# Two tiles of ctx and the weights in one transfer, the second x tile in another, and its normalizing earlier on VectorE

## The chip, the cores and the metric

The kernel runs on 8 NeuronCores of one Trainium2 chip. Each core takes 4 of the 32 batches and works alone; nothing is exchanged between cores. The metric is the device time of the slowest core in microseconds. A core has five engines with queues of their own: TensorE (PE; its weight loads are PEld), VectorE (DVE), ScalarE (ACT), GpSimd (POOL) and SyncE (SP). Transfers between DRAM and the on-chip memory are issued from the queues of SP and ACT and are carried by 16 DMA engines.

## The reference, cut to what matters

```python
def _layernorm(x, axis=-1, eps=1e-05):
    m = jnp.mean(x, axis=axis, keepdims=True)
    v = jnp.var(x, axis=axis, keepdims=True)
    return (x - m) / jnp.sqrt(v + eps)

def _L0_xattn_ref(pcd_up, pcd_down, Wq, Wk, Wv, Wskip):
    q = einsum('oc,bcn->bon', Wq, pcd_up);  k = einsum('oc,bcm->bom', Wk, pcd_down);  v = einsum('oc,bcm->bom', Wv, pcd_down)
    attention = softmax(einsum('bcn,bcm->bnm', q, k) / sqrt(C), axis=-1)
    return einsum('oc,bcn->bon', Wskip, pcd_up) + einsum('bnm,bcm->bcn', attention, v)

def _L0_ffn_ref(x, A, B, Wr):          # rows xf of x; K=64 experts of rank 16, top 16 with a softmax as gates
    top_vals, top_idx = top_k(xf @ Wr.T, 16)
    G = zeros.at[rows, top_idx].set(softmax(top_vals))
    return 2.0 * einsum('nkr,kdr->nd', einsum('nd,krd->nkr', xf, A) * G[:, :, None], B)

x = x + tanh(g_xattn) * _L0_xattn_ref(_layernorm(x), ctx_1024, Wq, Wk, Wv, Wskip)
x = x + tanh(g_ffn) * _L0_ffn_ref(_layernorm(x), A, B, Wr)
```

x is (32, 64, 512) and ctx_1024 is (32, 64, 128), all in float32.

## The kernel before, in words

A core's 4 batches of 64 channels make 2 tiles of 128 partitions by 512 columns. The attention is computed tile by tile. Tile 0 is normalized (`statistics`, `mean`, a power on GpSimd in `deviation_x`, `normalize`), and its energies against ctx come from TensorE in 4 units of 128 columns (`energies_first`, line 748). For each unit VectorE takes the row maxima (`largest`, line 526), ScalarE the exponentials with their row sums (`exps`, line 363), VectorE the reciprocals of the sums (`reciprocals`, line 538), and GpSimd, mostly, the division (`divide`). TensorE turns the probabilities round and multiplies them by the values. Tile 1 follows with `energies_last` and the same steps. Then come the second layer norm, the scores, the choice of the top 16 experts and the two large products of the feed-forward part with the weights a and b, each split into a high and a low half.

Instead of q and k apart, the kernel multiplies Wk and Wq with each other (line 920), scales the product on ScalarE (`qk_product`), and multiplies it with each tile of ctx (line 929); the result meets the normalized x in the energies. The values (`value`, line 735) use ctx a second time.

The order on every engine is written out by hand, one instruction behind another, and each waits for named semaphores. An instruction that waits therefore holds everything behind it on its engine. Between its real matmuls TensorE runs small ones without use (`keep_busy`, line 914): 28 at the start, then 8, 14 and so on at fixed places of the order.

The transfers before the change: SP issues qkc (Wq, Wk and ctx of tile 0, 128 rows of 1 KB), ctx of tile 1 (rows of 0.5 KB), the second half of x of tile 1 (rows of 1 KB), vs (the weights of values and skip with the gates), and then a, wr and b. ACT issues the first half of x of tile 0, its second half, and the first half of x of tile 1, and then loads its function table. `statistics(0)` on VectorE waits for each half of tile 0 in turn. TensorE's matmul on ctx of tile 1 has a wait of its own (`ctx_in`).

On VectorE the steps stand in this order before the change: statistics, mean and the two pieces of normalizing of tile 0; the maximum of unit 0 of tile 0; both statistics of tile 1; the maximum of unit 1; the mean of tile 1; the maximum of unit 2, the reciprocal of unit 0, the maximum of unit 3; the two pieces of normalizing of tile 1; the reciprocals of units 1 to 3; the maxima of tile 1. On ScalarE the exponentials of unit 0 are followed by the skip weights (`make_skip_w`, which needs vs), the exponentials of units 1 to 3, the copy of the values (`copy_v`), one division (`divide_by_act`) and the exponentials of tile 1. GpSimd's first division waits for both pieces of normalizing of tile 1 (`xn_made[1]` at 2). TensorE's `energies_last(0)` waits for the first piece, `energies_last(1)` for the second.

Of the kernel before, what the change touches and what calls it, by code (L numbers as in the profile page):

```python
# [13 lines left out]
P = 128  # L14
# [10 lines left out]
def build_program(batches, C, N, M, K, RANK):  # L25
# [12 lines left out]
    def dram(name, shape, kind="ExternalInput"):  # L38
        return nc.dram_tensor(name, shape, F32, kind=kind).ap()

    x_d = dram("x", [TILES, P, N])
    ctx_d = dram("ctx", [P, M])
    qkc_d = dram("qkc", [P, 2 * C + M])
    vs_d = dram("vs", [P, 2 * P + 2])
    wr_d = dram("wr", [P, CHUNKS, K])
    a_d = dram("a", [GROUPS, P, CHUNKS, 2 * P])
# [7 lines left out]
    def sb(name, shape, dt=F32, offset=0):  # L54
        nonlocal used
        gap = (offset - used) % LINE
        if gap:
            stack.enter_context(nc.sbuf_tensor(f"gap_before_{name}", [P, gap // 4], F32))
        size = 4 * int(np.prod(shape[1:]))
        used += gap + -(-size // 32) * 32  # L60
        return stack.enter_context(nc.sbuf_tensor(name, shape, dt))
# [4 lines left out]
    def sem(name):  # L66
        return stack.enter_context(nc.semaphore(name))

    def sems(name, count=TILES):
        return [sem(f"{name}{n}") for n in range(count)]  # L70


    qkc = sb("qkc_sb", [P, 2 * C + M])
    wq, wk = (qkc[:, n * C:(n + 1) * C] for n in range(2))
    ctx_last = sb("ctx_sb", [P, M])
    ctx = [qkc[:, 2 * C:2 * C + M], ctx_last[:]]
    vs = sb("vs_sb", [P, 2 * P + 2])
    wv_bd, ws_bd = (vs[:, n * P:(n + 1) * P] for n in range(2))
    g_both = vs[:, 2 * P:2 * P + 2]
# [96 lines left out]


    x0_in = sems("x0_in", 2)
    x1_in = sems("x1_in", 2)
    ctx_in = sem("ctx_in")  # L180
    qk_in = sem("qk_in")
    vs_in = sem("vs_in")
    wr_in = sem("wr_in")
# [67 lines left out]
    with stack, nc.Block() as block:  # L251

        @block.sync
        def _(sp):
            sp.dma_start(qkc[:], qkc_d).then_inc(qk_in, 16)
            sp.dma_start(ctx_last[:], ctx_d).then_inc(ctx_in, 16)
            sp.dma_start(x[1][:, N // 2:N], x_d[1, :, N // 2:N]).then_inc(x1_in[1], 16)
            sp.dma_start(vs[:], vs_d).then_inc(vs_in, 16)
            for s in range(2):
                chunks = slice(s * HALVES, (s + 1) * HALVES)  # L260
                sp.dma_start(a_raw[:, 0, chunks], a_d[0, :, chunks]).then_inc(a0_in[s], 16)
            sp.dma_start(wr_raw[:], wr_d).then_inc(wr_in, 16)
            for g in range(1, GROUPS):
                sp.dma_start(a_raw[:, g], a_d[g]).then_inc(a_in[g], 16)
            for g in range(GROUPS):
                sp.dma_start(b_raw[:, 2 * g:2 * g + 2], b_d[g]).then_inc(b_in[g], 16)

            for t in range(TILES):
                for n in range(2):
                    cols = slice(n * N // 2, (n + 1) * N // 2)  # L270
                    sp.wait_ge(result_made[t], n + 1)
                    sp.dma_start(out_d[t, :, cols], result[t][:, cols]).then_inc(stored, 16)
            sp.wait_ge(stored, 16 * 2 * TILES)
# [64 lines left out]
        def _(act):  # L338
            act.dma_start(x[0][:, 0:N // 2], x_d[0, :, 0:N // 2]).then_inc(x0_in[0], 16)
            act.dma_start(x[0][:, N // 2:N], x_d[0, :, N // 2:N]).then_inc(x0_in[1], 16)  # L340
            act.dma_start(x[1][:, 0:N // 2], x_d[1, :, 0:N // 2]).then_inc(x1_in[0], 16)
            nc.scalar.activation(table_warm[:], nc.const_aps.tensor(0.0, (P, 1), F32), ACT.Exp)

            def split_a(g):
# [157 lines left out]
        def _(dve):  # L502
# [1 line left out]
            for n in range(COLUMNS_COPIED):  # L504
                nc.vector.tensor_copy(copied_zero[:, n:n + 1], nc.const_aps.tensor(0.0, (P, 1), F32))

            def statistics(t):

                for s in range(2):
                    dve.wait_ge((x0_in if t == 0 else x1_in)[s], 16)  # L510
                    nc.vector.bn_stats(stats[t][:, s, :], x[t][:, s * N // 2:(s + 1) * N // 2]).then_inc(ln1_step[t], 1)

            def mean(t):

# [5 lines left out]
            def normalize(t, cols=slice(0, N)):  # L520
                dve.wait_ge(rstd_made[t], 1)
                nc.vector.tensor_scalar(xn[t][:, cols], x[t][:, cols], mean_var[t][:, 0:1], rstd[t][:], ALU.subtract, ALU.mult).then_inc(xn_made[t], 1)
# [13 lines left out]
            def reciprocals(t, u):  # L536
                dve.wait_ge(exp_made[t], u + 1)
                nc.vector.reciprocal(unit(prob_rec[t], t, u), ps_e[t][u][:, 2 * M:2 * M + 2]).then_inc(rec_made[t], 1)  # L538
# [118 lines left out]
                nc.vector.tensor_tensor(result[t][:, cols], ps_out[t][n], signed_x1[t][:, cols],  # L657
                                        ALU.add if x1_sign[t][n] > 0 else ALU.subtract).then_inc(result_made[t], 1)

            statistics(0)  # L660
            mean(0)
            normalize(0, slice(0, P))
            normalize(0, slice(P, N))
            largest(0, 0)
            statistics(1)
            largest(0, 1)
            mean(1)
            largest(0, 2)
            reciprocals(0, 0)
            largest(0, 3)  # L670
            normalize(1, slice(0, P))
            normalize(1, slice(P, N))
            reciprocals(0, 1)
            reciprocals(0, 2)
            reciprocals(0, 3)
# [49 lines left out]
        def _(pe):  # L725
# [196 lines left out]
            keep_busy(8, bank[7])  # L922
            pe.wait_ge(qk_made, 1)
            for t in range(TILES):
                if t == 1:
                    pe.wait_ge(ctx_in, 16)
                for b in range(2):
                    own = slice(b * C, (b + 1) * C)
                    w = nc.tensor.matmul(ps_g[t][own, 0:M], qk_product[own, :], ctx[t][own, :], start=True, stop=True)
                w.then_inc(g_made[t], 1)  # L930
# [106 lines left out]
```

## Time and profile before

| what | value |
|---|---|
| runs | median 49.24 us of 3, 48.9 to 50.13 |
| profiled execution | 48.77 us, with a span of 47.2 us on its slowest core (core 4); 1.57 us lie outside the span |
| spans of the cores | 46.8 to 47.2 us |
| busy share of the span | PE 91%, PEld 79%, DVE 62%, ACT 58%, POOL 41% |
| chain that ended last | PE 76%, DMA 8%, DVE 4%, issue 3%, POOL 1% |

The span runs from the first to the last instruction of a core. The busy shares are averages over the whole span; the stage that the change touches is the first quarter of it, and there the engines depend on each other far more than later. In the rows below times are microseconds from the start of the span of the core named, core 4 where none is. "PE bank L748" is TensorE writing a bank at line 748 of the kernel; "[0.53 <-PE bank L748]" says that the engine stood idle for 0.53 us before it, until TensorE's line 748 had finished; x2 says how many instructions a row merges.

### The profile page before, as it was taken

Reading aid. Unit: us, or ns where it says so; the run is one execution under the profiler, and the core shown is the slowest. Engines: PE = TensorE matmul, PEld = TensorE weight load, DVE = VectorE, ACT = ScalarE, POOL = GpSimd, SP = SyncE. Lnnn points to the kernel's source line nnn. Section 1 sums busy time; section 2 is a strip of 40 time slices with the busy share of each in tenths; the row PEclk is TensorE's granted clock in tenths of the full one; section 3 lists DMA queues with packets and bytes.
Section 4 is the critical chain, followed back from the end, with each engine's and each line's share of the span. In section 5 each row is a group of like instructions: output and inputs, shape, how many; then the busy total and the mean of one; then the engine's idle time right before and its main releaser. Section 6 shows DMA issues by size and latency. Waiting matters only on the chain.

```text
span 47.2 us, 1212 instructions; the slowest of 8 cores (46.8 to 47.2 us)
## 1 busy us (share of the span) xinstructions
PE 43.1 (91%) x339; PEld 37.3 (79%) x339; DVE 29.1 (62%) x105; ACT 27.2 (58%) x78; POOL 19.3 (41%) x30
## 2 busy tenths in 40 slices
PE   0999998999999999899999999999999999999700
PEld 0997886887876555679999999999888779999500
DVE  0803425998699754995879995999998406030120
ACT  0093160599999979789999999699942000000000
POOL 2300040031959497082589999303998000000000
PEclk9999999999999999999999999999999999999999
DMA  0389878999999999720000000000000000412003
GB/s 0 27 252 207 151 173 286 301 308 371 364 288 330 312 330 302 260 121 28 3 0 0 14 0 0 0 0 0 7 0 7 0 14 0 174 49 105 6 4 107
DMA packets 3031, 5.79 MB, mean 123 GB/s; under 512 B 336, under 2 KB 1872, under 8 KB 3024
## 3 DMA queue, kind: packets, MB, share of 16 engines
q1 hardware_dynamic: 2592, 5.31, 36.0%
q10 hardware_dynamic: 432, 0.39, 2.9%
q8 instruction: 3, 0.05, 0.4%
q14 instruction: 4, 0.03, 0.2%
HBM read 5.18 MB, written 0.52 MB: 121 GB/s over the span
## 4 chain that ended last, share of the span: by engine, by line
PE 76%; DMA 8%; DVE 4%; issue 3%; POOL 1%; ACTq 1%; DVEq 0%; POOLq 0%
PE bank L875 8%; DMA x_sb<-x 8%; PE bank L889 8%; PE bank L880 8%; PE bank L729 8%; PE bank L730 8%; PE bank L728 8%; PE bank L774 5%; PE bank L748 4%; PE bank L818 4%; PE bank L788 3%; PE bank L762 2%; PE bank L845 2%; PE bank L827 2%; PE bank L806 2%
## 5 line engine op out<-in xcount | busy, mean ns | idle before, releaser
L914 PE MATMUL bank<-const-bfloat16-1.0 128*128 128x128 bf16 x67 | 6.7, 269 | 1.1 <-PEq L36 1.1
L728 PE MATMUL bank<-b_hi,hgt_hi 128*128 128x256 f32 (+1 forms) x24 | 7.6, 316 | 0.0
L729 PE MATMUL bank<-b_lo,hgt_hi 128*128 128x256 f32 (+1 forms) x24 | 7.6, 316 | 0.0
L730 PE MATMUL bank<-b_hi,hgt_lo 128*128 128x256 f32 (+1 forms) x24 | 7.6, 316 | 0.0
L914 PEld LDWEIGHTS bank<-const-bfloat16-1.0 128*128 128x128 bf16 x67 | 5.7, 123 | 1.5 <-issue 1.2
L363 ACT ACTIVATE prob<-bank,minus_max 128x128 f32<-128x128 f32 x16 | 5.2, 402 | 1.6 <-DVE minus_max L526 1.6
L657 DVE TENSOR_TENSOR result<-bank,signed_x 128x256 f32<-128x256 f32 x4 | 1.6, 423 | 6.4 <-PE bank L730 6.4
L303 POOL TENSOR_TENSOR a_lo<-a_raw,a_hi 128x512 fp32r<-128x512 f32 x4 | 5.1, 1292 | 0.0
L307 POOL TENSOR_TENSOR b_lo<-b_raw,b_hi 128x512 fp32r<-128x512 f32 x3 | 3.8, 1295 | 2.7 <-ACT b_hi L357 2.7
L730 PEld LDWEIGHTS bank<-b_hi,hgt_lo 128*128 128x128 f32 x24 | 4.5, 188 | 0.4
L728 PEld LDWEIGHTS bank<-b_hi,hgt_hi 128*128 128x128 f32 x24 | 4.5, 188 | 0.4
L729 PEld LDWEIGHTS bank<-b_lo,hgt_hi 128*128 128x128 f32 x24 | 4.5, 188 | 0.4
L889 PE MATMUL bank<-xft_hi,a_lo 128*128 128x256 f32 x32 | 4.7, 282 | 0.0
L875 PE MATMUL bank<-xft_hi,a_hi 128*128 128x256 f32 x32 | 4.7, 282 | 0.0
L880 PE MATMUL bank<-xft_lo,a_hi 128*128 128x256 f32 x32 | 4.5, 282 | 0.0
L286 POOL TENSOR_TENSOR rstd<-mean_var,minus_half 128x1 f32<-128x1 f32 x2 | 1.1, 550 | 7.8 <-DVE mean_var L518 7.8
L296 POOL TENSOR_TENSOR prob_n<-prob,prob_rec 128x256 f32<-128x256 f32 x6 | 3.6, 613 | 1.6 <-DVE prob_rec L538 1.5
L875 PEld LDWEIGHTS bank<-xft_hi,a_hi 128*128 128x128 f32 x32 | 4.1, 188 | 0.2 <-issue 0.2
L357 ACT ACTIVATE b_hi<-b_raw 128x1024 fp32r<-128x1024 f32 x4 | 4.2, 1049 | 0.0
L889 PEld LDWEIGHTS bank<-xft_hi,a_lo 128*128 128x128 f32 x32 | 4.1, 188 | 0.0
L880 PEld LDWEIGHTS bank<-xft_lo,a_hi 128*128 128x128 f32 x32 | 4.0, 188 | 0.0
L312 POOL TENSOR_TENSOR a_lo<-a_raw,a_hi 128x512 fp32r<-128x512 f32 x2 | 2.6, 1284 | 2.4 <-DVE xf L569 1.7
(105 smaller groups left out, 85.7 us busy)
## 6 DMA issues: line engine op xcount, KB each, us to landing
b_raw<-b SPq DMA_DIRECT2D x4, 512.0 KB, 13.1
a_raw<-a SPq DMA_DIRECT2D x3, 512.0 KB, 9.8
a_raw<-a SPq DMA_DIRECT2D x2, 256.0 KB, 8.3
out<-result SPq DMA_DIRECT2D x4, 128.0 KB, 1.8
x_sb<-x ACTq DMA_DIRECT2D x3, 128.0 KB, 3.8
vs_sb<-vs SPq DMA_DIRECT2D x1, 129.0 KB, 5.6
qkc_sb<-qkc SPq DMA_DIRECT2D x1, 128.0 KB, 2.9
x_sb<-x SPq DMA_DIRECT2D x1, 128.0 KB, 5.6
```

The lines of the kernel that those rows point to most:

```text
L296: nc.gpsimd.tensor_tensor(unit(prob_n[t], t, u), unit(prob[t], t, u), unit(prob_rec[t], t, u).unsqueeze(2).to_broadcast([P, 2, M]), ALU.mu ...
L303: nc.gpsimd.tensor_tensor(a_lo[:, g, chunks], a_raw[:, g, chunks], a_hi[:, g, chunks].bitcast(F32), ALU.subtract).then_inc(a_lo_made, 1)
L307: nc.gpsimd.tensor_tensor(b_lo[:, j], b_raw[:, j], b_hi[:, j].bitcast(F32), ALU.subtract).then_inc(b_lo_made, 1)
L357: nc.scalar.activation(b_hi[:, own], b_raw[:, own], ACT.Copy).then_inc(b_hi_made, 1)
L363: w = nc.scalar.activation(unit(prob[t], t, u)[:, i], ps_e[t][u][:, i * M:(i + 1) * M], ACT.Exp, bias=unit(minus_max[t], t, u)[:, i:i + 1] ...
L728: nc.tensor.matmul(dst, hi_l, hi_r, start=start, stop=False)
L729: nc.tensor.matmul(dst, hi_l, lo_r, start=False, stop=False)
L730: return nc.tensor.matmul(dst, lo_l, hi_r, start=False, stop=stop)
L875: nc.tensor.matmul(dst, a_hi[:, g, c, own], xft_hi[:, c], start=n == 0 and c == 0, stop=False)
L880: nc.tensor.matmul(dst, a_hi[:, g, c, own], xft_lo[:, c], start=False, stop=False)
L889: w = nc.tensor.matmul(dst, a_lo[:, g, c, own], xft_hi[:, c], start=False, stop=n == 1 and c == CHUNKS - 1)
L914: nc.tensor.matmul(unused[:, 0:P], ones, ones, start=True, stop=True)
```

## The change

ctx of tile 1 joins qkc, which becomes 128 rows of 1.5 KB; its own transfer, tile, semaphore and wait go. The two transfers of x of tile 1, one from ACT and one from SP, become one of 128 rows of 2 KB, which SP issues second, behind qkc, with one semaphore. On VectorE `statistics` takes one half per call. The first half's statistics of tile 1 move ahead of the maximum of unit 0; the mean of tile 1 moves ahead of the maximum of unit 1; the first piece of normalizing of tile 1 moves ahead of the reciprocal of unit 0, and the second ahead of the maximum of unit 3.

```diff
-    ctx_d = dram("ctx", [P, M])
-    qkc_d = dram("qkc", [P, 2 * C + M])
+    qkc_d = dram("qkc", [P, 2 * C + 2 * M])
...
-    qkc = sb("qkc_sb", [P, 2 * C + M])
+    qkc = sb("qkc_sb", [P, 2 * C + 2 * M])
     wq, wk = (qkc[:, n * C:(n + 1) * C] for n in range(2))
-    ctx_last = sb("ctx_sb", [P, M])
-    ctx = [qkc[:, 2 * C:2 * C + M], ctx_last[:]]
+    ctx = [qkc[:, 2 * C + t * M:2 * C + (t + 1) * M] for t in range(TILES)]
...
             sp.dma_start(qkc[:], qkc_d).then_inc(qk_in, 16)
-            sp.dma_start(ctx_last[:], ctx_d).then_inc(ctx_in, 16)
-            sp.dma_start(x[1][:, N // 2:N], x_d[1, :, N // 2:N]).then_inc(x1_in[1], 16)
+            sp.dma_start(x[1][:, 0:N], x_d[1]).then_inc(x1_in, 16)
             sp.dma_start(vs[:], vs_d).then_inc(vs_in, 16)
...
             act.dma_start(x[0][:, N // 2:N], x_d[0, :, N // 2:N]).then_inc(x0_in[1], 16)
-            act.dma_start(x[1][:, 0:N // 2], x_d[1, :, 0:N // 2]).then_inc(x1_in[0], 16)
...
-            def statistics(t):
-
-                for s in range(2):
-                    dve.wait_ge((x0_in if t == 0 else x1_in)[s], 16)
-                    nc.vector.bn_stats(stats[t][:, s, :], x[t][:, s * N // 2:(s + 1) * N // 2]).then_inc(ln1_step[t], 1)
+            def statistics(t, s):
+
+                if t == 0:
+                    dve.wait_ge(x0_in[s], 16)
+                elif s == 0:
+                    dve.wait_ge(x1_in, 16)
+                nc.vector.bn_stats(stats[t][:, s, :], x[t][:, s * N // 2:(s + 1) * N // 2]).then_inc(ln1_step[t], 1)
...
-            statistics(0)
+            statistics(0, 0)
+            statistics(0, 1)
             mean(0)
             normalize(0, slice(0, P))
             normalize(0, slice(P, N))
+            statistics(1, 0)
             largest(0, 0)
-            statistics(1)
+            statistics(1, 1)
+            mean(1)
             largest(0, 1)
-            mean(1)
             largest(0, 2)
+            normalize(1, slice(0, P))
             reciprocals(0, 0)
+            normalize(1, slice(P, N))
             largest(0, 3)
-            normalize(1, slice(0, P))
-            normalize(1, slice(P, N))
             reciprocals(0, 1)
...
             for t in range(TILES):
-                if t == 1:
-                    pe.wait_ge(ctx_in, 16)
                 for b in range(2):
```

## Rows read from the trace of the kernel before

**Rows 1.** Chain of work that ended last: start us, us, what.
```profile
1.06 0.41 ACTq L339
1.50 3.80 DMA x_sb<-x
...
7.48 1.97 PE bank L748 x8
```

**Rows 2.** Timeline of VectorE, cores 4 (two rows), 3 and 6: start us, us, what.
```profile
5.39 0.43 DVE L511 BATCH_NORM_STATS2 stats<-x_sb 128x6 f32<-128x256 f32 x1 [0.70 <-DMA x_sb<-x]
8.26 0.42 DVE L526 TENSOR_REDUCE minus_max<-bank 128x2 f32<-128x256 f32 x1 [0.53 <-PE bank L748]
...
7.89 0.42 DVE L526 TENSOR_REDUCE minus_max<-bank 128x2 f32<-128x256 f32 x1 [0.79 <-PE bank L748]
...
7.88 0.42 DVE L526 TENSOR_REDUCE minus_max<-bank 128x2 f32<-128x256 f32 x1 [0.53 <-PE bank L748]
```

**Rows 3.** Spans and granted clocks of the cores.
```profile
core 6: 46.8 us, clock 1.000
```

**Rows 4.** Timeline of ScalarE, the first exponential and that of unit 3.
```profile
8.78 0.37 ACT L363 ACTIVATE prob<-bank,minus_max 128x128 f32<-128x128 f32 x1 [1.61 <-DVE minus_max L526]
...
11.22 0.42 ACT L363 ACTIVATE prob<-bank,minus_max 128x128 f32<-128x128 f32 x1
```

**Rows 5.** Busy tenths of ScalarE in 40 slices of the span.
```profile
ACT  0093160599999979789999999699942000000000
```

**Rows 6.** DMA queue of ACT: packets, MB, share of 16 engines.
```profile
q10 hardware_dynamic: 432, 0.39, 2.9%
```

**Rows 7.** Timeline, issues of transfers on the queues of SP and ACT.
```profile
1.06 0.38 SPq L255 DMA_DIRECT2D qkc_sb<-qkc  x1
...
1.49 0.42 SPq L256 DMA_DIRECT2D ctx_sb<-ctx  x1
...
1.99 0.45 ACTq L341 DMA_DIRECT2D x_sb<-x  x1
```

**Rows 8.** Transfers from issue to landing; the last line is of the four of x.
```profile
qkc_sb<-qkc SPq DMA_DIRECT2D x1, 128.0 KB, 2.9
...
ctx_sb<-ctx SPq DMA_DIRECT2D x1, 64.0 KB, 3.6
...
DMA to landing us min/median/max: 3.1/4.7/5.7
```

**Rows 9.** Timeline of TensorE, the fillers ahead of the first energies.
```profile
6.35 0.99 PE L914 MATMUL bank<-const-bfloat16-1.0 128*128 128x128 bf16 x14
```

**Rows 10.** Half a microsecond: busy per engine, PEclk, DMA share, GB/s.
```profile
5.00:5.50 0.50, 0.50 (x6) 0.35 (x4) 0.11 (x1) 0.00 (x0) 0.00 (x0) 1.00 0.71 99
```

**Rows 11.** Timeline of VectorE behind the first maximum, and GpSimd's power for tile 1.
```profile
8.60 0.74 DVE L511 BATCH_NORM_STATS2 stats<-x_sb 128x6 f32<-128x256 f32 x2
...
9.26 0.41 DVE L526 TENSOR_REDUCE minus_max<-bank 128x2 f32<-128x256 f32 x1
...
9.58 0.14 DVE L516 TENSOR_SCALAR stats<-stats 128x1 f32<-128x1 f32 x1
...
9.83 0.21 DVE L518 BATCH_NORM_AGGREGATE mean_var<-stats 128x2 f32<-128x12 f32 x1
9.96 0.40 DVE L526 TENSOR_REDUCE minus_max<-bank 128x2 f32<-128x256 f32 x1
...
10.18 0.55 POOL L286 TENSOR_TENSOR rstd<-mean_var,minus_half 128x1 f32<-128x1 f32 x1 [3.30 <-DVE mean_var L518]
...
10.35 0.40 DVE L526 TENSOR_REDUCE minus_max<-bank 128x2 f32<-128x256 f32 x1
10.85 0.73 DVE L522 TENSOR_SCALAR xn<-x_sb,mean_var,rstd 128x128 f32<-128x128 f32 x2
...
11.11 0.47 DVE L522 TENSOR_SCALAR xn<-x_sb,mean_var,rstd 128x384 f32<-128x384 f32 x1
...
11.50 0.23 DVE L538 RECIPROCAL prob_rec<-bank 128x2 f32<-128x2 f32 x2
```

More of the change, by code:

```diff
@@ L178, in build_program @@
     x0_in = sems("x0_in", 2)
-    x1_in = sems("x1_in", 2)
-    ctx_in = sem("ctx_in")
+    x1_in = sem("x1_in")
     qk_in = sem("qk_in")
@@ L1029 @@
             "x": np.ascontiguousarray(x[own].reshape(tiles, P, N)),
-            "ctx": np.ascontiguousarray(ctx[own].reshape(tiles, P, M)[1]),
-            "qkc": np.ascontiguousarray(np.concatenate([qk, ctx[own].reshape(tiles, P, M)[0]], axis=1)),
+            "qkc": np.ascontiguousarray(np.concatenate([qk, *ctx[own].reshape(tiles, P, M)], axis=1)),
             "vs": vs, "wr": wr, "a": a, "b": b,
```

## The prediction

> **What bounds the kernel now.** I read the chain of waits first. It begins with the second half of the first x tile, which lands 3.80 us after its issue, runs through that tile's statistics, the power on GpSimd that gives its reciprocal deviation, and the first normalized columns, and enters TensorE at 7.48 us [rows 1]. From there to the end it stays on TensorE, whose matmuls and fillers stand back to back, so the chain alone does not say which engine sets the pace.
>
> For that I set cores side by side. VectorE's first row maximum `largest(0, 0)` starts at 8.26 us on core 4, at 7.89 on core 3 and at 7.88 on core 6 [rows 2]. Core 4 spans 47.2 us, so 38.9 us follow the maximum there; core 6 spans 46.8 us [rows 3], and 38.9 us follow there too. What shifts that maximum therefore shifts the end by as much.
>
> Then the stage after it. ScalarE takes the first exponential at 8.78 us, 0.52 after the maximum starts, and is at nine tenths or more from 9.4 to 16.5 us (slices of 1.18 us) [rows 4, 5]. In this stage ScalarE is the bound: what keeps it waiting is paid, and what merely makes its other inputs earlier is not.
>
> **The transfers.** Each transfer has 128 rows, 8 for each of 16 DMA engines. The ACT queue's three transfers of x are 384 rows of 1 KB and 48 completions, the 432 packets of [rows 6]; 2.9% of 16 engines times 47.2 us is 21.9 us, so 57 ns per row of 1 KB. I estimate other rows by size at that rate.
>
> Before, the second x half (ACT queue, issued at 1.50) shares the engines with qkc (rows of 1 KB) and with ctx (rows of 0.5 KB, issued at 1.49) [rows 7]. After, qkc has rows of 1.5 KB, and in the place of ctx stands the whole second x tile with rows of 2 KB. So per engine 8 x 0.5 KB of qkc come on top, and up to 8 x 2 KB of x stand where 8 x 0.5 KB of ctx stood. Least: the x half goes ahead of the second tile; qkc's added 4 KB equal the 4 KB of ctx that are gone, and the cost is 0. Most, as far as bytes go: all of the second tile is ahead, 16 KB more, 16 x 57 ns = 0.91 us.
>
> Which end? Of the transfers issued together, qkc lands at 1.06 + 2.9 = 3.96 us and the first x half at 1.06 + 3.1 = 4.16; ctx lands at 1.49 + 3.6 = 5.09 and the second x half at 1.50 + 3.8 = 5.30 [rows 1, 7, 8]. Neither pair is 8 x 57 = 456 ns apart, which it would be if one queue's transfer were served wholly before the other's, and the one of half the size isn't far ahead either. So I take an even share by bytes: while the half tile moves, 8 KB of the second tile move too, and the balance is 4 + 8 - 4 = 8 KB, 8 x 57 = **0.46 us**. Nothing hides it: this landing is the first link of the chain. Between 0 and 0.91 it is the value in the middle, and both ends stay for the range.
>
> qkc itself grows by 4 KB per engine, 0.23 us. What it feeds on TensorE ends with 14 fillers at 6.35 + 0.99 = 7.34 us [rows 9], 0.14 before the first energies, which now start 0.46 later; the slack of 0.60 covers 0.23. The removed wait for ctx costs and gives nothing, as ctx was in at 5.09 and TensorE's work on it stood before those 14 fillers without a gap. ACT has one issue less and SP one less ahead of vs, a, wr and b, so these start about one issue earlier (0.5 us, 1.06 to 1.49 and on [rows 7]); nobody in the chain waited for them, vs being first used on ScalarE behind the first exponentials. Cost and gain: 0.
>
> **VectorE's order.** `statistics(1, 0)` now stands before `largest(0, 0)`, so its wait for the second tile blocks the first maximum. It takes 0.33 us from start to start, and 0.09 pass from a landing to its start (5.30 to 5.39 [rows 2]), so it is free when the tile has landed 0.42 before the maximum is due at 8.26, by 7.84. Before, the later half was in at 1.99 + 5.7 = 7.69 [rows 7, 8]; after, the bytes up to and with that tile are the same, and the maximum is due 0.46 later. Cost 0, with a slack of 0.6.
>
> Behind the first maximum I lay out the new order with the start-to-start times of [rows 2, 11]: one statistics 0.34 after it at 8.60, the added constant 0.33 later at 8.93 (half of 8.60 to 9.26), the aggregate 0.25 later at 9.18 (as 9.58 to 9.83). GpSimd starts the power 0.35 after the aggregate and takes 0.55, so the second tile's deviation is there at 10.08 and the first normalizing starts 0.12 later, at 10.20. The maxima of units 1 and 2 fit ahead of it: 9.18 + 0.13 + 2 x 0.32 = 9.95. Then 0.26 for the first columns (10.85 to 11.11), 0.07 for the reciprocal (9.96 to 10.35 less a maximum's 0.32), and 0.39 for the rest of the columns (11.11 to 11.50): the maximum of unit 3 starts at 10.92, where it was 10.35. ScalarE needs 0.52 from a maximum's start to its exponential: 11.44. Before, ScalarE came to it at 11.22, from its own queue [rows 4]. So ScalarE now waits **0.22 us**, on the engine that bounds the stage. Ends: 0 if the normalizing overtakes what I laid out, 0.57 if no slack of ScalarE existed; I take 0.22, as its own row shows the slack.
>
> What the earlier normalizing gives: TensorE takes the second tile's energies behind fillers and GpSimd's first division behind the normalizing. Both may start earlier; but the second tile's first maximum stands behind the reciprocal of unit 3, which waits for ScalarE, so it gains nothing. Gain 0, and not below 0 as nothing waits for those longer.
>
> **Sum.** 0.46 + 0.22 = 0.68 us later. The profiled execution took 48.77 us, 1.57 more than its span: 49.45. The runs shown have a median of 49.24 and a lowest of 48.9, so the profiled one was quick; I set the base at 49.1, between the three, and forecast **49.8 us**, 1.1% over the median. A measurement of this kernel can tell about 2% (0.98 us) from no change, so that is "same".
>
> **Rivals.**
> *Queue order kinder than I think.* The x half passes ahead of the second tile: term one is 0 to 0.2, the ScalarE wait stays: 49.1 + 0.3 = 49.4. For it: the halves' issues are as close as 0.01 us. Against: ctx, issued in that place, landed first. Chance 0.25.
>
> *Slower: the x half is served behind the whole second tile.* Then term one is 0.91, and more: between 5.00 and 5.50 us the DMA moved only 99 GB/s, though transfers were waiting [rows 10]. Before, this lull hit the second tile, which had time; now the x half could stand in it, for another 0.5. 0.91 + 0.22 = 1.13 to 1.63: 50.2 to 50.7, say 50.4. It decides from a landing of the second x half later than 6.05 us (5.30 + 0.75, as 0.75 + 0.22 is about the 0.98). For it: in both pairs the SP transfer landed first, by 0.2. Against: only by half of what a whole transfer takes. Chance 0.25. The Trainium skill, page "DMA: Bandwidth & Descriptors", section "Queues, rings and completion order", says that each DMA engine goes round its queues packet by packet and drains a whole packet of several descriptors before it switches. By that rule the x half would come behind a whole share of the second tile, which is this rival's time and not the forecast's; the 0.2 us between the landings speaks for part of it only.
>
> *Late tile.* The second tile lands after its due time and holds the first maximum through VectorE's queue; at a landing of 9.0 us it costs 0.7 beyond the 8.30 that then counts: 50.5. For it: the lull, and 5.7 us from issue to landing before. Against: the same bytes in front, and an issue 0.47 earlier. Chance 0.07.
>
> *Faster: fewer, larger transfers land sooner.* If the cost lies in transfers and not in bytes, ctx's share goes and the x half lands up to 0.2 earlier; the fillers' end at 7.34 stops the gain at 0.14 on core 4, and on core 3, where the maximum waited 0.79 for TensorE against 0.53 elsewhere [rows 2], at about 0.37 below core 4. With ScalarE's wait gone this gives 48.73; from the quick 48.77 of the profiled execution, and with the span's outside no longer, 48.4, and 48.2 if measured some tenths low: I say 48.7. Against: ctx of 64 KB took 3.6 us and the x half of 128 KB 3.8, so they waited side by side and not in turn. Chance 0.08. The same page, section "Rules for kernel authors", advises to merge many small transfers into one large one; by that rule this rival's time would come.
>
> **How the numbers follow.** Forecast 0.35 (49.5 to 50.2), kinder order 0.25, slower queue 0.25, late tile 0.07, faster 0.08. Over 50.2: four fifths of the slower queue (0.20), most of the late tile (0.05) and an edge of the forecast (0.03), 0.28. Under 48.26: a third of the faster case, 0.03. The rest, 0.69, is within 2%. The range leaves out the outermost fifth: from 48.9, the kinder order with a quick base, to 50.6, inside the slower queue's case.
>
> **What would show it.** The second half of the first tile's statistics starts near 5.85 instead of 5.39; the first maximum near 8.7; a wait of ScalarE on VectorE's maxima besides the first, near 0.2 us; TensorE's matmuls after 21 us unchanged. If the x half lands at 5.3 or earlier, term one is wrong; if ScalarE's exponentials run on without a gap, term two is; if VectorE's statistics of the second tile wait on DMA, the late tile was the case.

## The result, and the profile after

The changed kernel takes **53.53 us** (median of 6 runs, 52.31 to 54.53), the kernel before 49.69 us beside it (6 runs, 48.9 to 50.88). The ratio is **1.0715**, with a 95% interval from 1.0606 to 1.0823. It is slower by about 7%, where 49.8 us and no measurable change were forecast. Ratios here leave out runs in which some cores were disturbed; medians hold all runs.

The profiled execution took 53.1 us. The spans and clocks of its cores:

```profile
core 0: 51.5 us, clock 0.963
core 1: 49.2 us, clock 1.000
core 2: 50.8 us, clock 0.966
...
core 5: 50.6 us, clock 0.966
...
core 7: 49.0 us, clock 1.000
```

Two things differ from [rows 3]. Every core is longer, the quickest by 2.2 us over core 6 of before. And three cores stand out, 0, 2 and 5: their mean granted clock is lower, on both dies.

The chain of waits of core 0 (start us, us, what), which answers to [rows 1]:

```profile
1.06 0.41 ACTq L335
1.51 6.89 DMA x_sb<-x
...
10.58 3.42 PE bank L747 x8
```

The second half of the first x tile, the "x half" from here on, is still the first link, but takes 6.89 us from issue to landing where it took 3.80, and the first energies take 3.42 us where they took 1.97. VectorE's timeline of the same core shows the first, and TensorE's the second:

```profile
4.34 0.43 DVE L508 BATCH_NORM_STATS2 stats<-x_sb 128x6 f32<-128x256 f32 x1 [2.14 <-DMA x_sb<-x]
8.48 0.43 DVE L508 BATCH_NORM_STATS2 stats<-x_sb 128x6 f32<-128x256 f32 x1 [3.72 <-DMA x_sb<-x]
...
11.88 0.42 DVE L523 TENSOR_REDUCE minus_max<-bank 128x2 f32<-128x256 f32 x1 [0.72 <-PE bank L747]
```

```profile
6.63 1.01 PE L913 MATMUL bank<-const-bfloat16-1.0 128*128 128x128 bf16 x14
10.58 3.42 PE L747 MATMUL bank<-g_bd,xn 128*128 128x256 f32 x8 [2.93 <-DVE xn L519]
```

The statistics of the x half start at 8.48 us; on core 4 of before it was 5.39 [rows 2]. On the eight cores they start from 6.82 to 8.48 us, median 7.46; before, from 4.76 to 5.39, median 5.18. That is a shift of 2.3 us in the middle and of 3.1 us from slowest core to slowest core, and the slowest core is what counts.

Core 0 against core 4 of before adds up as follows:

- the x half's statistics: 8.48 - 5.39 = 3.09 us;
- from there to the first energies: 2.10 us in place of 2.09, nothing;
- from the start of the energies to the first maximum: 11.88 - 10.58 = 1.30 in place of 8.26 - 7.48 = 0.78, so 0.52;
- all that follows the first maximum: 51.5 - 11.88 = 39.62 in place of 38.94, so 0.68.

The sum is 4.30 us, and the spans differ by 51.5 - 47.2 = 4.3.

**The transfers.** The second tile, issued on SyncE at 1.50, lands 6.7 us later, at 8.2; the x half lands at 8.4.

```profile
x_sb<-x SPq DMA_DIRECT2D x1, 256.0 KB, 6.7
```

The DMA between 4.5 and 6 us of core 0 (last three columns: PEclk, DMA share, GB/s), against [rows 10]:

```profile
4.50:5.00 0.50, 0.50 (x8) 0.39 (x5) 0.27 (x1) 0.22 (x1) 0.00 (x0) 1.00 0.41 41
5.00:5.50 0.50, 0.50 (x7) 0.38 (x4) 0.00 (x0) 0.01 (x1) 0.00 (x0) 1.00 0.02 6
5.50:6.00 0.50, 0.50 (x6) 0.42 (x6) 0.00 (x0) 0.00 (x0) 0.00 (x0) 1.00 0.52 129
```

For one whole microsecond almost nothing moves, with the x half, the second tile and vs still under way. Seven of the eight cores fall to 84 GB/s or less for at least half a microsecond between 4.5 and 6 us. Before, the lull stands in the same place (99 GB/s from 5.00 to 5.50 us on core 4), but there the x half was in at 5.30 [rows 1].

**TensorE's clock.** The row of the granted clock on core 0's page:

```profile
PEclk9999999955799999999999999999999999999998
```

A slice is 51.5 / 40 = 1.29 us, so the two fives cover 10.3 to 12.9 us, most of the first energies. Five tenths is the lower of the two levels, 1.2 GHz. TensorE had stood idle for 2.93 us before them. On cores 2 and 5 it was idle for 2.04 and 1.80 us, and the energies took 3.49 and 3.32 us. Core 1 was idle for 2.11 us and kept 1.97:

```profile
9.23 1.97 PE L747 MATMUL bank<-g_bd,xn 128*128 128x256 f32 x8 [2.11 <-DVE xn L519]
```

Core 4 was idle for 2.89 us and kept 1.96. So an idle time of about two microseconds can bring the fall, but its length alone does not say on which core.

### The profile page after: what moved, and what is told of

It reads as the page before. It is cut to its first block, busy times and chain, and to the rows that moved or that the text cites. A ratio compares the mean times of both kernels' runs of the same rounds, so it can differ in the third digit from the quotient of the medians.

```text
span 51.5 us, 1208 instructions; the slowest of 8 cores (49.0 to 51.5 us)
## 1 busy us (share of the span) xinstructions
PE 44.7 (87%) x339; PEld 38.5 (75%) x339; DVE 29.1 (57%) x105; ACT 27.5 (53%) x78; POOL 19.3 (38%) x30
## 3 DMA queue, kind: packets, MB, share of 16 engines
HBM read 5.18 MB, written 0.52 MB: 111 GB/s over the span
## 4 chain that ended last, share of the span: by engine, by line
PE 72%; DMA 13%; DVE 4%; issue 3%; POOL 1%; ACTq 1%; DVEq 0%; POOLq 0%
DMA x_sb<-x 13%; PE bank L874 8%; PE bank L729 7%; PE bank L728 7%; PE bank L727 7%; PE bank L879 7%; PE bank L888 7%; PE bank L747 7%; PE bank L773 4%; PE bank L817 4%; PE bank L787 3%; PE bank L761 2%; PE bank L844 2%; PE bank L826 2%; PE bank L805 2%
## 5 line engine op out<-in xcount | busy, mean ns | idle before, releaser
L747 PE MATMUL bank<-g_bd,xn 128*128 128x256 f32 x8 | 3.4, 604 | 2.9 <-DVE xn L519 2.9
L747 PEld LDWEIGHTS bank<-g_bd,xn 128*128 128x128 f32 x8 | 2.5, 329 | 3.6 <-issue 3.1
L299 POOL TENSOR_TENSOR a_lo<-a_raw,a_hi 128x512 fp32r<-128x512 f32 x4 | 5.1, 1295 | 0.0
L508 DVE BATCH_NORM_STATS2 stats<-x_sb 128x6 f32<-128x256 f32 x4 | 1.7, 422 | 5.9 <-DMA x_sb<-x 5.9
```

The lines of the kernel that those rows point to most:

```text
L299: nc.gpsimd.tensor_tensor(a_lo[:, g, chunks], a_raw[:, g, chunks], a_hi[:, g, chunks].bitcast(F32), ALU.subtract).then_inc(a_lo_made, 1)
L747: nc.tensor.matmul(ps_e[0][q][:, 0:2 * M], xn[0][:, q * P:(q + 1) * P], g_bd[:].rearrange("p b m -> p (b m)"), start=True, stop=True).then ...
```

## The experiments

In each kernel I read, core by core, when the statistics of the x half start ("x half"; where one row merges them with those of the first half, the end of the row less 0.43 us, the length of one), when the first maximum starts, and what of the span follows it ("rest"). Before, the rest is 38.75 to 39.05 us.

### Which part of the change costs

**The transfers alone:** as the changed kernel, with VectorE's order as before.

```diff
-            statistics(1, 0)
             largest(0, 0)
+            statistics(1, 0)
             statistics(1, 1)
-            mean(1)
             largest(0, 1)
+            mean(1)
...
```

> The changed kernel's transfers with VectorE's order of before. Theory A (the second half of the first x tile comes in with the whole second tile, beside which it is served, and in the lull): it still lands at 6.7 to 8.4 us, the first maximum stays at 9.7 to 12 us on the cores, and the time is the changed kernel's less about 0.4 us, some 53 us. Rival B (VectorE's new order, with its wait for the second tile ahead of the first maximum, is most of it): within 0.5 us of the kernel before, about 49.5 us.

Measured: 52.53 us (52.24 to 52.86, 4 runs) against 49.34. The x half is at 5.65 to 8.09 us, median 7.14; four cores have a clock of 0.963 to 0.967. By the medians the transfers carry 3.2 of the 3.8 us lost.

**The order alone:** as the kernel before, with VectorE's order as changed.

```diff
-            statistics(0)
+            statistics(0, 0)
+            statistics(0, 1)
             mean(0)
...
+            statistics(1, 0)
             largest(0, 0)
-            statistics(1)
+            statistics(1, 1)
+            mean(1)
...
```

> The transfers of before with the changed kernel's order on VectorE. Theory A: the second half of the first x tile lands as before, 4.7 to 5.3 us; what follows the first maximum grows from 38.9 to 39.3 us, so some 0.4 us over the kernel before, about 49.6 us, with ScalarE's exponential of unit 3 waiting 0.2 us. Rival B: some 3 us over the kernel before.

Measured: 49.55 us, ratio 1.0026 (0.9967 to 1.0086). The order costs nothing that can be measured. Its rest is 39.06 us in the mean of the cores against 38.92 before. The late tile of the rivals does show here, on four cores: the second tile's statistics hold the first maximum, as on core 5, where energies from 7.37 us would have given it at about 8.16 and it came at 8.55:

```profile
8.20 0.43 DVE L510 BATCH_NORM_STATS2 stats<-x_sb 128x6 f32<-128x256 f32 x1 [1.25 <-DMA x_sb<-x]
8.55 0.41 DVE L525 TENSOR_REDUCE minus_max<-bank 128x2 f32<-128x256 f32 x1
```

**ctx merged alone:** ctx of tile 1 inside qkc, the halves of x of tile 1 on their two queues, the order of before. SyncE's half of tile 1 then goes out at 1.50 us in ctx's place.

```diff
             sp.dma_start(qkc[:], qkc_d).then_inc(qk_in, 16)
-            sp.dma_start(ctx_last[:], ctx_d).then_inc(ctx_in, 16)
             sp.dma_start(x[1][:, N // 2:N], x_d[1, :, N // 2:N]).then_inc(x1_in[1], 16)
```

> Only ctx joins qkc; the two halves of the second x tile stay two transfers on the two queues, SP's half now second there; order of before. Theory A by bytes: beside the second half of the first tile stand rows of 1 KB and not of 2 KB, so it lands between the two kernels, at 5.4 to 6.2 us on the slowest cores, 0.3 to 1.0 us over the kernel before (49.5 to 50.2). Rival C (merging ctx, with larger rows of qkc ahead, is what costs): 52 us or more. Rival D (only the size of the second tile's rows or its arrival as one transfer counts): as before, 49.2.

Measured: 50.55 us, ratio 1.026 (1.0161 to 1.0359), between theory A and rival C. The x half is at 4.96 to 5.24 us on four cores and at 6.08 to 6.93 on the other four, with nothing between. On core 1, where it is late, the DMA's lull lies before it (43 GB/s from 5.0 to 5.5 us):

```profile
6.92 0.43 DVE L506 BATCH_NORM_STATS2 stats<-x_sb 128x6 f32<-128x256 f32 x1 [1.97 <-DMA x_sb<-x]
...
5.00:5.50 0.50, 0.50 (x6) 0.36 (x4) 0.00 (x0) 0.00 (x0) 0.00 (x0) 1.00 0.27 43
```

The x half isn't all of this loss. On cores 0 and 2 it is early, but the second tile lands late, and VectorE waits 1.56 and 1.05 us for it behind the first maximum. On core 0 (x half at 5.14 us, span 48.6) the rest is 40.59 us:

```profile
9.99 0.75 DVE L506 BATCH_NORM_STATS2 stats<-x_sb 128x6 f32<-128x256 f32 x2 [1.56 <-DMA x_sb<-x]
```

**The second tile merged alone:** ctx apart as before, the second tile in one transfer behind it.

```diff
             sp.dma_start(ctx_last[:], ctx_d).then_inc(ctx_in, 16)
-            sp.dma_start(x[1][:, N // 2:N], x_d[1, :, N // 2:N]).then_inc(x1_in[1], 16)
+            sp.dma_start(x[1][:, 0:N], x_d[1]).then_inc(x1_in, 16)
...
-            act.dma_start(x[1][:, 0:N // 2], x_d[1, :, 0:N // 2]).then_inc(x1_in[0], 16)
```

> The second x tile goes in one transfer on SyncE as in the change, but ctx of tile 1 stays a transfer of its own ahead of it, so that the tile is issued at 1.99 us in place of 1.50; VectorE's order of before. Theory, moment: at 1.5 us only the 64 KB of ctx stand beside the x half as before, its statistics start at 4.8 to 5.4 us, and the time is 49.0 to 49.7 us. Rival, form: rows of 2 KB crowd the x half out also when they come 0.5 us later; its statistics start at 6 to 8 us, and the time is 51 to 53 us.

Measured: 49.09 us, ratio 1.0024 (0.9955 to 1.0093), x half at 4.45 to 5.49 us. The slowest core's landing:

```profile
5.49 0.43 DVE L512 BATCH_NORM_STATS2 stats<-x_sb 128x6 f32<-128x256 f32 x1 [0.52 <-DMA x_sb<-x]
```

The same 256 KB with the same rows of 2 KB, issued at 1.97 us in place of 1.50, do no harm. The theory of the moment holds, that of the form falls. In this run the tile is also third in SyncE's queue, behind ctx, where it was second; no run tells the later time from the later place.

**The second tile in two transfers on one queue:** the transfers alone, with rows of 1 KB.

```diff
-            sp.dma_start(x[1][:, 0:N], x_d[1]).then_inc(x1_in, 16)
+            sp.dma_start(x[1][:, 0:N // 2], x_d[1, :, 0:N // 2]).then_inc(x1_in[0], 16)
+            sp.dma_start(x[1][:, N // 2:N], x_d[1, :, N // 2:N]).then_inc(x1_in[1], 16)
```

> The changed transfers in VectorE's order of before, but the second x tile goes as two transfers with rows of 1 KB, both on SyncE, the first at 1.50 and the second near 2.0 us. Theory, moment: 128 KB stand beside the x half at 1.5 us and 128 KB more 0.5 us later; its statistics start at 5.5 to 7.0 us, between the runs with ctx merged alone (4.5 to 6.9) and with the transfers alone (5.7 to 8.1), and the time is 50.5 to 52 us. Rival, form: without rows of 2 KB the x half is back at 4.8 to 5.4 us, and the time is 49.0 to 49.8 us.

Measured: 50.54 us, ratio 1.0293 (1.0172 to 1.0415). The x half is at 4.77 to 7.13 us, median 5.69: wider than expected at the early end, but late on three cores by about a microsecond or more, without any row of 2 KB. It costs what ctx merged alone costs, and it too has 128 KB issued beside the x half. The slowest core of the profiled run, core 2, doesn't wait for the x half: qkc lands there 3.9 us after its issue, and the energies start at 8.99 us behind the fillers. The larger qkc has a price of its own on such a core; in the changed kernel every core's energies wait for the normalized x.

### Queue, volume, or both

**Both on ScalarE's queue:** the second tile goes out behind the x half on ScalarE's queue, at 1.98 us; beside the x half SyncE issues vs (129 KB).

```diff
-            sp.dma_start(x[1][:, 0:N], x_d[1]).then_inc(x1_in, 16)
...
             act.dma_start(x[0][:, N // 2:N], x_d[0, :, N // 2:N]).then_inc(x0_in[1], 16)
+            act.dma_start(x[1][:, 0:N], x_d[1]).then_inc(x1_in, 16)
```

> As the first run here, but the whole second x tile is issued on ACT's queue behind the first tile's halves and so comes behind them in the same queue; on SP vs is second. Theory A: the first tile's second half is beside vs (rows of 1 KB) and lands at 5.2 to 6.0 us; the time is 49.2 to 50.2 us, the gain against the first run 3 us. Rival E (it is the lull at 4.5 to 6 us as such, whatever is beside): it lands at 6.5 us or later all the same and the time stays over 52 us.

Measured: 51.23 us, ratio 1.0316 (1.016 to 1.0472). The x half is at 5.70 to 7.87 us, median 6.12. The time lies between the two theories. To stand first in its queue doesn't bring the x half in early.

**Queues exchanged:** the transfers alone, with the x half on SyncE and the second tile on ScalarE.

```diff
-            sp.dma_start(x[1][:, 0:N], x_d[1]).then_inc(x1_in, 16)
+            sp.dma_start(x[0][:, N // 2:N], x_d[0, :, N // 2:N]).then_inc(x0_in[1], 16)
...
-            act.dma_start(x[0][:, N // 2:N], x_d[0, :, N // 2:N]).then_inc(x0_in[1], 16)
+            act.dma_start(x[1][:, 0:N], x_d[1]).then_inc(x1_in, 16)
```

> The changed transfers in the order of VectorE of before, with two of them exchanged between the queues: the second half of the first x tile (x half) goes on SyncE's queue behind qkc, the whole second x tile on ScalarE's queue behind the first half. The same bytes go out at the same times. Theory, order of the queues: each DMA engine empties what SyncE's queue gave it before what ScalarE's gave it at the same time; then the x half lands early, its statistics start at 4.8 to 5.6 us as before, and the time is 49.3 to 50.2 us. Rival, volume: the x half is late because 512 KB more stand in flight beside it, whichever queue holds it; then its statistics start at 6.0 to 8.1 us as in the run with the transfers alone, and the time is 51.5 to 53 us.

Measured: 51.83 us (50.81 to 52.23, 4 runs) against 49.06. The x half is at 5.30 to 7.07 us, median 6.57; beside it stand the tile's 256 KB, not the 512 of the expectation. On core 5 (lines of the transfers: KB, us from issue to landing):

```profile
7.07 0.43 DVE L508 BATCH_NORM_STATS2 stats<-x_sb 128x6 f32<-128x256 f32 x1 [2.48 <-DMA x_sb<-x]
...
x_sb<-x ACTq DMA_DIRECT2D x1, 256.0 KB, 5.6
...
x_sb<-x SPq DMA_DIRECT2D x1, 128.0 KB, 5.5
```

On this core the two transfers come in together. Over the cores the x half lands 0.1 to 1.1 us ahead of the tile, where after it lands 0.1 to 0.4 behind it. The volume beside it is worth at least 1.4 us (6.57 against 5.18). Whether the order of the queues is worth the half microsecond to 7.14 is not shown: the profiled run was the quickest of its four, and two kernels further down with the changed transfers have medians of 6.89 (the same number of waits) and 7.27 (longer fillers).

Put side by side, by what is issued next to the x half on the other queue at about 1.5 us, the medians of the eight cores form a row: 64 KB (ctx), 5.18 before and 4.90 with the second tile merged alone; 128 or 129 KB, 5.66 with ctx merged alone, 5.69 with two transfers and 6.12 with vs; 256 KB, 6.57 with the queues exchanged, 7.14 with the transfers alone and 7.46 after.

**Held back:** SyncE waits until the x half is in before it issues the second tile and all behind it; otherwise the transfers alone.

```diff
             sp.dma_start(qkc[:], qkc_d).then_inc(qk_in, 16)
+            sp.wait_ge(x0_in[1], 16)
             sp.dma_start(x[1][:, 0:N], x_d[1]).then_inc(x1_in, 16)
```

> The changed kernel's transfers with VectorE's order of before, and SyncE waits for the second half of the first x tile before it issues the second tile and all that follows. Theory A (what counts is what is in flight beside that half): only qkc is beside it, it lands at 4.5 to 5.3 us on all cores, the second tile at 7 to 7.8, and the time is that of the kernel before or up to 0.4 us less, 48.9 to 49.4 us. Rival E (a lull of the transfers at 4 to 5.5 us stops whatever is in flight then): it lands at 6 us or later on some cores and the time is over 50.5 us.

Measured: 49.07 us, ratio 0.9978 (0.994 to 1.0016). The x half is at 4.37 to 4.85 us, median 4.63, and its statistics follow those of the first half without a gap (x2):

```profile
4.53 0.75 DVE L509 BATCH_NORM_STATS2 stats<-x_sb 128x6 f32<-128x256 f32 x2 [2.34 <-DMA x_sb<-x]
...
4.75 0.33 SPq L254 DMA_DIRECT2D x_sb<-x  x1
```

With nothing issued beside it the x half lands earlier than before the change, and the whole loss is gone though every later transfer starts some 3 us later. qkc has its 192 KB here too, so its size alone doesn't delay the x half. TensorE's fillers now end behind the normalizing, so the earlier landing isn't yet paid back.

**The kernel before, held back:** the same wait of SyncE ahead of vs, nothing else changed.

```diff
+            sp.wait_ge(x0_in[1], 16)
             sp.dma_start(vs[:], vs_d).then_inc(vs_in, 16)
```

> The kernel before, where SyncE waits for the second half of the first x tile before it issues vs and all that follows. Theory A: that half lands as before or up to 0.3 us sooner, the second tile clearly sooner than 7.6 us as vs, a and wr are not beside it; the time is as before, 49.2 us, up to 0.3 less. Rival E: the lull comes with the first transfers alone and the second tile lands at 7 us or later again. Rival H (holding the weights back starves a later stage): slower by 0.5 us or more, with ScalarE waiting for a or wr near 15 us.

Measured: 48.75 us, ratio 0.99 (0.9814 to 0.9986), x half at 4.46 to 5.06 us, median 4.74. Even what the kernel before issues behind the x half cost it some 0.4 us; ctx and the second tile, still beside it, cost 0.1 (4.74 against 4.63).

### The clock

**Longer fillers:** the changed kernel with 38 fillers in place of 14 ahead of the first energies.

```diff
-            keep_busy(14, bank[7])
+            keep_busy(38, bank[7])
```

> The changed kernel with 38 fillers in place of 14 ahead of the first energies, some 1.7 us more of busy TensorE (24 x 71 ns). Theory F (the second half of what was lost is TensorE's clock, which falls on those cores where TensorE stands idle ahead of the first energies): no core shows a granted clock near 0.966, the first energies take 1.97 us on all cores and not 3.3 to 3.5, and the time falls by about 1.3 us, to some 52 us; cores without the fall keep their spans. Rival G (the fall comes from something else, an execution's chance): clocks near 0.966 on some cores as before and no gain, 53.5 us.

Measured: 52.08 us, ratio 1.0618 (1.0539 to 1.0698). In the profiled run all cores are at 0.999 or more, and the first energies take 1.94 to 1.97 us on each, as on core 2:

```profile
9.73 1.97 PE L747 MATMUL bank<-g_bd,xn 128*128 128x256 f32 x8 [0.83 <-DVE xn L519]
```

The medians differ by 1.45 us; the ratios by about 0.01, some 0.5 us, with intervals that overlap. By the traces, cores 0, 2 and 5 of the changed kernel lose 0.52, 0.25 and 0.08 us ahead of the first maximum, and their rest is 39.62 to 40.24 where the other cores' is 39.19 to 39.36. So the fall costs a core about 0.8 to 1.1 us (core 0: 0.52 + 39.62 - 39.30, core 2: 0.25 + 40.17 - 39.30), and the time less where another core is slower anyway.

### One wait less on VectorE

Even cores at full clock have a rest of 39.19 to 39.36 us after, and of 39.14 to 39.38 with the transfers alone, 0.3 over before. The row that differs is the reciprocal of unit 3. With the transfers alone, on core 4, ScalarE finishes the last row sum of that unit at 13.73 us, and the reciprocal starts half a microsecond later:

```profile
13.48 0.25 ACT L358 ACTIVATION_READ_ACCUMULATOR prob<-bank,minus_max 128x1 f32 x1
...
14.24 0.17 DVE L535 RECIPROCAL prob_rec<-bank 128x2 f32<-128x2 f32 x1 [0.81 <-ACT prob L358]
```

The merged tile has one semaphore, so its second statistics wait for nothing. **The same number of waits:** the transfers alone, with a second wait, met already, put back in its place.

```diff
-                elif s == 0:
+                else:
                     dve.wait_ge(x1_in, 16)
```

> The changed kernel's transfers with VectorE's order of before (the first run) and one more wait for the second tile, already met, ahead of its second statistics, so that VectorE's queue holds as many waits as in the kernel before. In the first run 39.1 to 39.4 us follow the first maximum on cores with an undisturbed clock, 38.9 before, and the reciprocal of unit 3 starts 0.5 us after its exponentials' row sums and not 0.1. Theory W (where in its instruction stream VectorE stands decides that gap): 38.9 us again and 0.1. Rival X (the later transfers decide it): 39.1 to 39.4 and 0.5 again.

Measured: 52.55 us (one run), since the late landing is untouched. But on the cores whose energies took 1.97 us the rest is back at 38.84 to 39.13 us, and on core 2 the reciprocal follows the row sums, in at 13.45, after 0.11 us:

```profile
13.20 0.25 ACT L358 ACTIVATION_READ_ACCUMULATOR prob<-bank,minus_max 128x1 f32 x1
...
13.56 0.17 DVE L535 RECIPROCAL prob_rec<-bank 128x2 f32<-128x2 f32 x1 [0.40 <-ACT prob L358]
```

The pattern repeats, with spans given to 0.1 us: the kernels with one wait (after, transfers alone, held back, second tile merged alone, both on ScalarE's queue, queues exchanged) have rests from 39.00 us up; those with two in the order of before have 38.75 to 39.05 (before, before held back, two transfers) and 38.71 to 38.98 (ctx merged alone, on the six cores whose second tile wasn't late). The idle time before the reciprocal tells them apart more sharply: where the energies took 1.97 us and the second tile wasn't late, it is 0.80 to 0.82 us with one wait and 0.36 to 0.42 with two, and with the changed order 1.01 to 1.03 (after, longer fillers) and 0.61 to 0.62 (order alone). Why a wait that is met already brings a later instruction forward is not shown by any run.

### Versions that give the slack back

**Held back, with both waits:** the two edits together.

```diff
+            sp.wait_ge(x0_in[1], 16)
             sp.dma_start(x[1][:, 0:N], x_d[1]).then_inc(x1_in, 16)
...
-                elif s == 0:
+                else:
```

> The changed transfers held back behind the x half (first run of that kind: 49.07 us, 0.998 of before), and the wait that is already met ahead of the second statistics of tile 1, which gave 0.3 us back in the run with the transfers alone. Theory: the 0.3 us come back here too, what follows the first maximum is 38.8 to 39.0 us, and the time 48.7 to 48.9 us. Rival: the 0.3 us belonged to the late landing and there is nothing to give back; the time is 49.0 to 49.2 us.

Measured: 48.82 us, ratio 0.9968 (0.9943 to 0.9993). The rest is 38.89 to 38.97 on seven cores and 39.23 on one, where the second tile came late. The traces give the 0.3 us back; of the time, the median gained 0.25 and the ratio only 0.001, inside its interval.

**Fewer fillers, at both places:** the last kernel with

```diff
-            keep_busy(8, bank[7])
+            keep_busy(4, bank[7])
...
-            keep_busy(14, bank[7])
+            keep_busy(6, bank[7])
```

> As the run above, with TensorE's fillers cut from 8 to 4 ahead of the weights' product and from 14 to 6 behind it, since the first energies now start behind the fillers (7.1 to 7.7 us) and no longer behind the transfer. Theory: the first energies start 0.3 to 0.6 us earlier on the cores where fillers end last, and the time is 48.3 to 48.5 us. Rival: with fewer fillers TensorE's granted clock falls, the first energies take 3.3 us or more in place of 1.97 us, and the time is 50 us or more.

Measured: 48.55 us, ratio 0.9888 (0.9846 to 0.9929). The theory's gain shows, and part of the rival's loss: the energies start at 6.51 to 7.08 us, and on cores 0 and 5 of the profiled run they took 3.65 and 3.61 us, and these cores span 48.3 and 48.2 us where the others span 46.3 to 46.7. Their granted clock reads 0.997, so the record doesn't show a fall of it as the cause; TensorE's product with ctx had taken 1.12 us there, 0.65 on core 6. The line of core 5:

```profile
7.08 3.61 PE L748 MATMUL bank<-g_bd,xn 128*128 128x256 f32 x8
```

**Fewer fillers, behind the product only:** 14 to 6, the 8 stay.

```diff
-            keep_busy(14, bank[7])
+            keep_busy(6, bank[7])
```

> As the run before it, but only the fillers behind the weights' product are cut, from 14 to 6. Theory: the first energies start 0.2 to 0.5 us earlier, and the time is 48.4 to 48.7 us, a little above the run with both cut. Rival: the clock falls as in the rival there, with first energies of 3.3 us or more and 50 us or more.

Measured: 48.49 us (48.4 to 48.89, 12 runs), ratio 0.9912 (0.9885 to 0.994), as the theory had it. The energies take 1.97 us on every core. This is the version that I would keep: about 0.9% below the kernel before, and steady. The kernel before with the hold alone measured 0.99 (0.9814 to 0.9986), so no run shows that the changed transfers add to the gain, and fewer fillers were not tried there.

## Why the prediction was wrong

**The bound** was read rightly: the x half is the first link before and after, and what it loses the end loses (3.09 of 4.30 us, with 0.01 lost on the way to the energies).

**Term one failed, in its size.** It was 0.46 us, 8 KB more on each DMA engine at 57 ns per KB, with 0.91 as the most that bytes could cost. The x half's start moved by 2.3 us in the median and by 3.1 from slowest to slowest core. Both the bytes and the price of each were too small. The profile gives the DMA's mean GB/s (last column) up to the x half's landing, 0.09 us before its statistics: core 4 before, core 0 after, core 4 held back.

```profile
0.00:5.30 5.30, 4.20 (x39) 3.92 (x40) 1.44 (x15) 1.71 (x3) 0.74 (x8) 1.00 0.59 127
...
0.00:8.39 8.39, 6.54 (x62) 5.55 (x62) 1.44 (x15) 2.53 (x6) 0.74 (x8) 1.00 0.63 142
...
0.00:4.42 4.42, 3.31 (x32) 3.15 (x32) 1.25 (x15) 1.49 (x2) 0.75 (x8) 1.00 0.39 104
```

These are 657, 1163 and 449 KB (of 1024 bytes). Held back, qkc and the first x tile, with nothing else under way, are 448 KB. In the median of the cores the bytes grow from 622 to 956 KB, by 21 KB per engine and not 8, and take 2.3 us more, some 110 ns per KB and not 57. By that working, an estimate from medians, 21 x 57 ns = 1.2 us of the shift are volume and 1.1 us the lower rate. qkc and both x tiles are 704 KB: bytes issued behind the second tile, of vs and the weights, moved ahead of the x half's last ones, where the prediction's most stopped at the tile. Nor did the x half, of half the tile's size, get ahead by an even share: it lands 0.1 to 0.4 us behind the second tile.

The lull is part of the lower rate, not all of it. Core 7 after moves 109 GB/s or more in every half microsecond from 4.5 to 7 us, and its x half starts at 6.82 us, still 1.6 over the median of before. How much the lull adds elsewhere is argued; no run took it away. A landing is that of the slowest of 16 engines; whether the others had run ahead is not shown.

**The slower rival came nearest**, and its condition, a landing after 6.05 us, came true at 8.40. It was too small as well: it gave the lull 0.5 us and the x half a place right behind the tile's bytes, 1.13 to 1.63 in all. I gave it 0.25 since ctx and the x half landed 0.2 apart before. But ctx has 64 KB, and the row of volumes shows what that hid: 64 KB beside the x half cost little and 256 much. The Trainium skill, page "DMA: Bandwidth & Descriptors", section "Queues, rings and completion order", says that a DMA engine empties a whole packet of several descriptors from one queue before it goes to the next. The landings at 8.2 and 8.4 us agree with it in their order; the 1163 KB moved by then, and the run with the queues exchanged, still 1.4 us late, show that it takes more than such an order to explain the loss.

**The ctx merge moved the tile forward.** The prediction saw the tile step into ctx's place, but counted its issue 0.47 us earlier only as help for the tile. That earlier place, right behind qkc, was the cost: the tile merged alone, at 1.97 us, gives 1.0024, and half a tile moved forward by the ctx merge alone gives 1.026, though there a late second tile shares in the loss.

**TensorE's clock was not in the sum at all.** The prediction took a late landing to shift the rest unchanged. A shift of some two microseconds left TensorE idle for as long, and on three cores its first energies ran at the lower clock, for 0.8 to 1.1 us more on each. It needed term one to be that wrong to come into play.

**Term two had the right size and little effect.** The exponential of unit 3 on ScalarE was to come 0.22 us later. After, on core 1, it starts 13.17 - 10.53 = 2.64 us behind the first; before it was 11.22 - 8.78 = 2.44 [rows 4], so 0.20 more:

```profile
10.53 0.37 ACT L358 ACTIVATE prob<-bank,minus_max 128x128 f32<-128x128 f32 x1 [3.58 <-DVE minus_max L523]
...
13.17 0.37 ACT L358 ACTIVATE prob<-bank,minus_max 128x128 f32<-128x128 f32 x1
```

The order alone shows the same 2.64 us, and its end moved by 0.14 us at the rest and by nothing measurable in the time. So most of that wait reached the end, as forecast; it is lost beside term one.

**The wait that went.** Only ctx's removed wait was spoken of. The merged tile takes one off VectorE too, and that costs 0.3 us at the rest in the order of before and some 0.2 in the changed one (39.30 against 39.06), more than term two.

**The other rivals.** The late tile did not decide: after, the first maximum waits for TensorE. The faster one rested on fewer transfers landing sooner. The Trainium skill, same page, section "Rules for kernel authors", advises to coalesce many small transfers. Here merging the tile's two halves changed nothing (1.0024) and merging ctx lost 2.6%, so the measurement speaks against it for transfers with such a neighbour.

## What to carry to other kernels

Ask of a merged transfer what it lets go out earlier, and beside what: a late, large transfer issued together with the one that the chain waits for takes it along to its own landing, and the slowest of eight cores sets the price. If the first transfer matters, hold the rest back until it is in; a wait on the issuing queue cost nothing here, measured 0.99 in the kernel before and, with shorter fillers, 0.9912 in the changed one. And when a landing moves by microseconds, check what the idle engine does meanwhile, since a matmul behind a long gap may run at half the clock, as on three cores here.

## What the runs showed of the hardware that was not expected

- A lull of the DMA at about 4.5 to 5.5 us with transfers under way: 41 and 6 GB/s on core 0 after, 99 GB/s in [rows 10], and none below 109 on core 7 after. Its cause stays open.
- Eight equal energies took 1.94 to 1.97 us at the full clock and 3.32 to 3.49 us where the clock fell after an idle time of 1.80 to 2.93 us. Cores 1 and 4, with 2.11 and 2.89 us idle, kept it. Cores 0 and 5 with fewer fillers at both places took 3.65 and 3.61 us at a granted clock of 0.997 and without such an idle time; the cause of that stays open.
- A wait that is met already, ahead of an instruction on VectorE, brings a reciprocal behind it forward by 0.4 us (0.11 in place of 0.51 us behind ScalarE's row sums) and the end by 0.3 us.
